# A graph network's first table, filled across setup and the first units of the first stage

**Profiler page.** How to read it: one execution, slowest core, us unless ns; L and a number is a source line. 1 busy time by engine, 2 the same in 40 slices (tenths; PEclk the granted TensorE clock), 3 DMA queues, 4 the chain that set the end, 5 groups by cost and what they waited for, 6 DMA issues and landing times. The chain is left out here.

```text
span 8235.7 us, 145584 instructions
## 1 busy us (share of the span) xinstructions
PE 5767.6 (70%) x31574; PEld 4064.6 (49%) x31574; DVE 5127.7 (62%) x14004; ACT 4322.5 (52%) x10294; POOL 5637.1 (68%) x4923
## 2 busy tenths in 40 slices
PE   0222227777777667777777777888877777799998
PEld 0222225656566545555565555666643333355554
DVE  1222214544444445577787785777777777799999
ACT  0000002234444445568888896888853233377777
POOL 0777777767777776646665664444447777799999
PEclk7555558999999889889999998999989998899999
DMA  9888876779999999988888898999942223244443
GB/s 316 303 286 289 291 256 188 216 234 328 323 329 336 295 199 243 237 251 261 265 266 266 275 280 253 306 307 309 306 144 86 92 94 96 95 147 147 147 147 122
DMA packets 1310955, 1921.00 MB, mean 233 GB/s; under 512 B 169869, under 2 KB 632177, under 8 KB 1310672
## 3 DMA queue, kind: packets, MB, share of 16 engines
q1 hardware_dynamic: 1098502, 1471.88, 52.2%
q0 software_dynamic: 150528, 289.36, 17.3%
q10 hardware_dynamic: 61690, 157.43, 5.2%
HBM read 1036.71 MB, written 929.20 MB: 239 GB/s over the span
## 5 line engine op out<-in xcount | busy, mean ns | idle before, releaser
L670 POOL DMA_INDIRECT hop_raw<-R,idx_g x784 | 847.8, 1081 | 473.6 <-issue 394.1
L679 POOL DMA_INDIRECT T<-hop_rows,idx_s x784 | 848.8, 1083 | 421.2 <-issue 217.7
L1652 POOL DMA_INDIRECT layer_raw<-R,idx_g x392 | 435.6, 1111 | 571.7 <-issue 561.9
L789 PE MATMUL ps<-ident,first_raw 128*128 128x128 f32 x392 | 109.0, 433 | 812.9 <-DMA first_raw<-in_x_dram,idx_g 812.9
L646 POOL DMA_INDIRECT edges_raw<-R,idx_g x392 | 429.6, 1096 | 218.1 <-issue 184.5
L670 POOL DMA_INDIRECT first_raw<-in_x_dram,idx_g x392 | 417.7, 1066 | 225.7 <-issue 123.6
L810 ACT COPY first_xt<-ps 128x512 f32<-128x512 f32 x98 | 57.4, 586 | 974.3 <-PE ps L789 974.3
L2136 POOL TENSOR_TENSOR inv_root<-f_var,minus_half 128x12 f32<-128x12 f32 x204 | 478.5, 2346 | 56.4 <-DVE f_var L2277 56.4
L1881 POOL DMA_INDIRECT s_h<-xa,idx_t x392 | 393.2, 1003 | 178.3 <-issue 127.0
L1890 POOL DMA_INDIRECT T<-att_rows,idx_s x392 | 432.1, 1102 | 119.5 <-issue 117.9
L837 DVE COPY first_rows<-row_place 128x16 f32 (+1 forms) x98 | 17.8, 182 | 791.4 <-PE ps L796 791.4
(11 more groups left out here) (301 smaller groups left out, 20287.6 us busy)
## 6 DMA issues: line engine op xcount, KB each, us to landing
T<-fill SPq DMA_DIRECT2D x196, 512.0 KB
T<-fill ACTq DMA_DIRECT2D x196, 512.0 KB
hop_na<-T SPq DMA_DIRECT2D x392, 256.0 KB
layer_nag<-T SPq DMA_DIRECT2D x196, 512.0 KB
T<-fill ACTq DMA_DIRECT2D x196, 264.0 KB
hop_nag<-T SPq DMA_DIRECT2D x196, 264.0 KB
f_ag<-T SPq DMA_DIRECT2D x196, 264.0 KB
R<-edges_rows SPq DMA_DIRECT2D x196, 256.0 KB, 14.1
```

Source lines behind the costliest of these rows:

```text
L670: nc.gpsimd.indirect_dma_start(raw[:, s, j, :], None, from_table[:, :], bass.IndirectOffsetOnAxis(ap=idx_g[:, s, j:j + 1], axis=0)).then_i ...
L679: nc.gpsimd.indirect_dma_start(to_table[:, :], bass.IndirectOffsetOnAxis(ap=idx_s[:, u % 4, j:j + 1], axis=0), rows_out[:, u % 4, j, :], None,
L1652: nc.gpsimd.indirect_dma_start(raw[:, s, j, :], None, R5[:, :], bass.IndirectOffsetOnAxis(ap=idx_g[:, s, j:j + 1], axis=0)).then_inc(q["ga ...
```

**Timings so far.**

- time, median of 3: 8271.21 us
- the profiled execution's own time: 8237.31 us
- its span: 8235.7 us
- mean granted TensorE clock: 0.877
- GpSimd busy: 5637.1 us, 68%
- TensorE busy: 5767.6 us, 70%
- VectorE busy: 5127.7 us, 62%
- ScalarE busy: 4322.5 us, 52%

**Reference program.**

```python
for layer in (L0, L1, L2, L3):                 # four graph networks, one after the other
    x = _layernorm(x + layer(x, src, dst, ...))
...
# N = 100000 nodes of 128 floats, 50000 edges sorted by dst; the part that bears on the change (L0):
def _sage_conv(x, edge_index, W_l, W_r, b):
    src, dst = (edge_index[0], edge_index[1])
    msg = jnp.take(x, src, axis=0)
    summed = jax.ops.segment_sum(msg, dst, num_segments=n)
    cnt = jax.ops.segment_sum(jnp.ones((src.shape[0],), x.dtype), dst, num_segments=n)
    agg = summed / jnp.maximum(cnt, 1.0)[:, None]
    return agg @ W_l + x @ W_r + b
h = jax.nn.relu(_sage_conv(x, edge_index, W_l1, W_r1, b1))
return _sage_conv(h, edge_index, W_l2, W_r2, b2)
```

**Patch.** T1 is filled by 12 writes in the first setup block, 72 in the second, and 14 behind each of the first eight units of the first stage (112). The wait for all of them moves from the end of the second block to the first scatter. In the first stage the gathered rows, the result rows, the two index buffers and the semaphores of the indirect DMAs get eight slots; the scatter of a unit follows the gather of the unit eight after it; T45 is filled by the ScalarE queue behind the writes of T23; the loop body holds eight units.

```diff
+        SORT_FILLS, MORE_FILLS = 12, 14
+        FIRST_FILLS = N_UNITS - NS * MORE_FILLS
...
-                    with act.Fori(0, N_UNITS // 2) as i:
-                        act.dma_start(unit_rows(T1, i * UNIT), fill1[:, :, :].rearrange("p j f -> p (j f)")).then_inc(s_zero, 16)
+                    with act.Fori(0, SORT_FILLS) as i:
+                        act.dma_start(unit_rows(T1, i * UNIT), fill1[:, :, :].rearrange("p j f -> p (j f)")).then_inc(s_fill, 16)
...
-                    sp.wait_ge(s_zero, 16 * N_UNITS)
...
-                    with act.Fori(N_UNITS // 2, N_UNITS) as i:
+                    with act.Fori(SORT_FILLS, FIRST_FILLS) as i:
...
         def hop_first_phase(x_table, to_table):
...
+            LATE = 8
...
-                raw, xT, agg, mask, out_rows = (several("raw", 4, (G, D)), several("xt", 4), several("agg", 4), several("mask", 4),
-                                                several("rows", 4, (G, T1W)))
+                raw, xT, agg, mask, out_rows = (several("raw", 8, (G, D)), several("xt", 4), several("agg", 4), several("mask", 4),
+                                                several("rows", 8, (G, T1W)))
+                take_from, put_to = several("from", 8, (G,), I32), several("to", 8, (G,), I32)
...
-                    gather_and_scatter(pool, q, raw, out_rows, x_table, to_table, ["tr"], 4)
...
+                                t.passed(q["idx"], s)
+                                t.passed(q["tr"], s - NS)
+                                for j in range(G):
+                                    nc.gpsimd.indirect_dma_start(
+                                        raw[:, s, j, :], None, x_table[:, :],
+                                        bass.IndirectOffsetOnAxis(ap=take_from[:, s, j:j + 1], axis=0)).then_inc(q["gath"][s], 16)
+                            u = s - LATE
+                            if t.valid(u):
+                                if isinstance(t.i, int) and t.i * NS + u == 0:
+                                    pool.wait_ge(s_fill, 16 * N_UNITS)
...
+                                t.passed(q["sidx"], u)
+                                t.passed(q["rows"], u)
+                                for j in range(G):
+                                    nc.gpsimd.indirect_dma_start(
+                                        to_table[:, :], bass.IndirectOffsetOnAxis(ap=put_to[:, u % NS, j:j + 1], axis=0),
...
-                            for k in range(2):
-                                sp.dma_start(unit_rows(T45, t.i * (NS * UNIT) + (2 * s + k) * UNIT), fill45[:, :]).then_inc(s_zero, 16)
...
+                                if isinstance(t.i, int) and t.i == 0:
+                                    with act.Fori(FIRST_FILLS + s * MORE_FILLS, FIRST_FILLS + (s + 1) * MORE_FILLS) as i:
+                                        act.dma_start(unit_rows(T1, i * UNIT), fill1[:, :, :].rearrange("p j f -> p (j f)")).then_inc(s_fill, 16)
+                                for table, fill in ((T23, fill23), (T45, fill45)):
+                                    for k in range(2):
+                                        act.dma_start(unit_rows(table, t.i * (2 * NS * UNIT) + (2 * s + k) * UNIT), fill[:, :]).then_inc(s_zero, 16)
```

More of the change, by code:

```diff
@@ L139, in build, with take @@
         row_dma_pool = [[sems(f"row_moved{k}", ES), [0] * ES] for k in range(6)]
-        pool_dma_pool = [[sems(f"pool_moved{k}", ES), [0] * ES] for k in range(2)]
-        def take(units, names, dmas=(), row_dmas=(), pool_dmas=()):
+        pool_dma_pool = [[sems(f"pool_moved{k}", NS), [0] * NS] for k in range(2)]
+        def take(units, names, dmas=(), row_dmas=(), pool_dmas=(), pool_slots=ES):
             q = {}
@@ L149, in take @@
                 steps[k][1] += units
-            for pool, pairs in ((dma_pool, dmas), (row_dma_pool, row_dmas), (pool_dma_pool, pool_dmas)):
+            for pool, pairs, slots in ((dma_pool, dmas, NS), (row_dma_pool, row_dmas, ES), (pool_dma_pool, pool_dmas, pool_slots)):
                 for k, (name, by) in enumerate(pairs):
-                    q[name] = Steps(pool[k][0], pool[k][1], by)
-                    slots = len(pool[k][0])
-                    pool[k][1] = [before + by * in_slot(units, slots, slot) for slot, before in enumerate(pool[k][1])]
+                    q[name] = Steps(pool[k][0][0:slots], list(pool[k][1][0:slots]), by)
+                    for slot in range(slots):
+                        pool[k][1][slot] += by * in_slot(units, slots, slot)
             return q
@@ L256, in build @@
         fill45 = early.enter_context(nc.sbuf_tensor("fill45", [P, G * 2 * D], F32))
-        s_zero = sem("s_zero")
+        s_zero, s_fill = sem("s_zero"), sem("s_fill")
+        SORT_FILLS, MORE_FILLS = 12, 14
+        FIRST_FILLS = N_UNITS - NS * MORE_FILLS
         LINES = 125
@@ L743, in hop_first_phase @@
         def hop_first_phase(x_table, to_table):
-            q = take(E_UNITS, ["idx", "tr", "cp", "scan", "post", "sidx", "rows"], [], [("keep", 16), ("saved", 16)], [("gath", 64), ("scat", 64)])
+            q = take(E_UNITS, ["idx", "tr", "cp", "scan", "post", "sidx", "rows"], [], [("keep", 16), ("saved", 16)], [("gath", 64), ("scat", 64)], NS)
+            LATE = 8
             with ExitStack() as sub:
@@ L755, in _, with body @@
                 def _(pool):
-                    gather_and_scatter(pool, q, raw, out_rows, x_table, to_table, ["tr"], 4)
+                    limit = pool.to_reg(bound)
+                    def body(t):
+                        for s in range(NS):
+                            t.value(q["idx"], s)
+                            t.value(q["tr"], s - NS)
+                            t.value(q["sidx"], s - LATE)
+                            t.value(q["rows"], s - LATE)
+                        for s in range(NS):
+                            if t.valid(s):
+                                pool.wait_ge(s_tp, 4)
+                                t.passed(q["idx"], s)
[8 more added lines that the diff above has]
+                                    pool.wait_ge(s_fill, 16 * N_UNITS)
+                                pool.wait_ge(s_tp, 4)
+                                t.passed(q["sidx"], u)
[3 more added lines that the diff above has]
+                                        to_table[:, :], bass.IndirectOffsetOnAxis(ap=put_to[:, u % NS, j:j + 1], axis=0),
+                                        out_rows[:, u % NS, j, :], None,
+                                        bounds_check=limit, oob_is_err=False).then_inc(q["scat"][u], 16)
+                    turns(pool, NS, E_UNITS, body, lag=LATE)
+                    for s in range(NS):
+                        pool.wait_ge(q["scat"][s], q["scat"].base[s] + 64 * in_slot(E_UNITS, NS, s))
                 @block.sync
@@ L763, in body @@
                     def body(t):
-                        for s in range(ES):
+                        for s in range(NS):
                             u = s - 4
@@ L771, in body @@
                             t.passed(q["scan"], s - 4)
-                            sp.dma_start(mask[:, s, :], keep_row[bass.ds(t.row(s, UNIT), UNIT)].partition_broadcast(P)).then_inc(q["keep"][s], 16)
-                            for k in range(2):
-                                sp.dma_start(unit_rows(T45, t.i * (NS * UNIT) + (2 * s + k) * UNIT), fill45[:, :]).then_inc(s_zero, 16)
-                    turns(sp, ES, E_UNITS, body, lag=4)
-                    sp.wait_ge(s_zero, 16 * (3 * N_UNITS + 4))
+                            sp.dma_start(mask[:, s % 4, :], keep_row[bass.ds(t.row(s, UNIT), UNIT)].partition_broadcast(P)).then_inc(q["keep"][s], 16)
+                    turns(sp, NS, E_UNITS, body, lag=4)
+                    sp.wait_ge(s_zero, 16 * (2 * N_UNITS + 4))
                     for s in range(ES):
@@ L798, in body @@
                                 last.then_inc(q["post"][u], 1)
-                    turns(pe, ES, E_UNITS, body, lag=2)
+                    turns(pe, NS, E_UNITS, body, lag=2)
                 @block.scalar
@@ L809, in body @@
                                 t.passed(q["saved"], s - 4)
[L810 to L814, removed]
+                                nc.scalar.copy(xT[:, s % 4, :], ps[s % 2][:, :]).then_inc(q["cp"][s], 1)
+                                if isinstance(t.i, int) and t.i == 0:
+                                    with act.Fori(FIRST_FILLS + s * MORE_FILLS, FIRST_FILLS + (s + 1) * MORE_FILLS) as i:
+                                        act.dma_start(unit_rows(T1, i * UNIT), fill1[:, :, :].rearrange("p j f -> p (j f)")).then_inc(s_fill, 16)
+                                for table, fill in ((T23, fill23), (T45, fill45)):
+                                    for k in range(2):
+                                        act.dma_start(unit_rows(table, t.i * (2 * NS * UNIT) + (2 * s + k) * UNIT), fill[:, :]).then_inc(s_zero, 16)
+                    turns(act, NS, E_UNITS, body)
                 @block.vector
@@ L818, in body @@
```

(16 more changed lines are left out.)

**After the run.** Change in run time: -0.66%.

The kernel after takes 8209.52 us (median of five, 8198.87 to 8229.63) against 8271.63 us before (8259.81 to 8277.99): 62 us less by the medians. The ratio of the two kernels' executions is 0.9934, with a 95% interval of 0.9923 to 0.9945, which is 55 us less.

A forecast was written before the change was run, and what follows sets the result against it. GpSimd's issue of indirect DMAs was taken to bound the first stage; T1 full at 253 us, 20 us past the 233 us break-even, put at 16 us for lost overlaps, gave 8287 us, 8 times in 10 between 8262 and 8308.

The forecast's parts named there:

- a kernel faster by over 0.2%: Whole kernel: the outcome of a gain over 0.2%, chance 0.12, against 0.40 within 0.2% and 0.48 slower.
- GpSimd's indirect DMAs set the pace of the first stage: First stage: gathers and scatters take about 1053 us of GpSimd and nearly nothing else stops them, so eight slots gain nothing.
- the stage ends when T1 is full plus the groups still to come: First stage: its end is the T1 fill plus remaining gathers and scatters; nine gather groups done earlier gain 50 us.
- T1 was forecast full at 253 us: First stage: the last T1 fill lands after seven units and 14 us, 108 + 131 + 14 = 253 us.
- the 233 us at which the change would gain nothing: First stage: break-even end of the T1 fill, from 183 us before and 50 us gained by early gathers.
- The start of the stage: End of setup: 72 fills take until 95 us, and the first stage starts there.
- the first copy: First stage: its first copy comes 13 us after the stage starts, at 108 us.
- a unit with its fills: First eight units of the first stage: fills of 11 and 5 us plus 2 us of other traffic, 18 to 19 us.
- these parts together cost 16 us: First stage: T1 full 20 us past break-even, put at 16 us because a few GpSimd overlaps with scans fall away.
- everything behind that stage was taken to run as before: Later stages: no term was given for them; the first stage's 16 us stood for the whole difference.
- The way named as the strongest to the other side: Setup and first units: fills at 401 GB/s throughout, setup ten us shorter, T1 full at 225 us, kernel 8263 us.

**Why the prediction was right or wrong.**

The main cause of the gain of 62 us is not in the part that was changed. Eight unrolled units instead of four made VectorE's instruction stream 109 instructions longer, and that moved the loop of the second hop stage, hundreds of lines further on, within the 128-instruction blocks in which code is fetched. That stage went from 1493.1 to 1433.8 us. With 108 instructions that do nothing added to VectorE alone in the kernel before, ahead of its later loops, it took 1442.3 us and the whole kernel 0.9916 of its time (0.9899 to 0.9932); with VectorE's code in the kernel after moved back by 18 added instructions, it took 1497.3 us, and the kernel 1.0021 (1.0011 to 1.0030).

The prediction, 8287 us with a range down to 8262, had the wrong sign; a kernel faster by over 0.2% had been given a chance of 0.12. Step by step:

- That GpSimd's indirect DMAs set the pace of the first stage, so that eight slots have no stall to remove, held: gathers and scatters were busy for 417.7 and 392.6 us before, for 423.1 and 391.9 us after, and before, 241.6 us of GpSimd's idle time inside the stage are its own issue and 2 us anything else. After, the first units, which ScalarE's fills hold up, add 47 us of waits for VectorE's index rows and 43.2 us for T1; these 90 us outweigh the 83 us by which the stage starts sooner.
- That the stage ends when T1 is full plus the groups still to come held in form: T1 was forecast full at 253 us and the first scatter went at 247.9 us, 15 us past the 233 us at which the change would gain nothing, where 20 had been forecast. The start of the stage was put at 95 us and came at 99.6; the first copy at 108 and came at 109.7; a unit with its fills at 18 to 19 us and took 17.3 us (138.2 us from the first copy to the ninth, at 247.96 us, for eight units).
- That these parts together cost 16 us held, though 4 of the 20 us had been taken off by a guess: with the later code of all engines moved back by added waits, VectorE's to its old place within the blocks, the changed kernel took 1.0017 of the time before (1.0007 to 1.0027), which is 14 us, and with VectorE's code alone moved back 1.0021, which is 17 us.
- The step that failed is the one that took the 16 us of the first stage for the whole difference: everything behind that stage was taken to run as before. The term that was missing is about -69 to -79 us: the 55 to 62 us of gain plus the 14 to 17 us that the change itself costs. Of it 59 us are seen in the second hop stage (47 to 65 us between any trace with the one place of the loop and any with the other). Where the rest lies is not shown. The source of the later stages is the same, but not the place of their code.
- The way named as the strongest to the other side, T1 full at 225 us by faster fills and a shorter setup, with 8263 us, was not what happened: T1 was full only 5 us sooner than forecast.

The mechanism, as far as it is shown: the loop has 309 instructions of 64 bytes and touches four blocks of 8 KB both before and after, and is fetched again in every turn, 97 and 103 instruction packets in 1100 us. Each turn has a stop at the jump back and one at the first block boundary; in each of the 20 stops at the boundary of the trace before, one of these packets starts. VectorE's waits from 3800 to 4800 us, before (total, times, longest):

```profile
DVE idx_g L692 <- issue: 44.4, 17, 3.1
DVE hop_mrs L1543 <- issue: 34.8, 9, 4.5
DVE hop_mrs L1543 <- ACT hop_nout L731: 23.7, 7, 4.0
DVE hop_mrs L1543 <- ACT hop_msd L726: 2.9, 1, 2.9
```

And after:

```profile
DVE idx_g L693 <- issue: 54.6, 19, 3.9
DVE hop_nz L1617 <- issue: 26.2, 18, 2.2
```

By these, the stop at the jump took 2.6 us a turn before (44.4 us in 17) and 2.9 us after (54.6 in 19); the one at the boundary 3.6 us before and 1.5 us after (26.2 in 18). The 3.6 us are the 17 stops ahead of the same instruction, 61.4 us in all, of which the profile puts 34.8 us down to issue and the rest to operations of ScalarE; the stop is there in every turn. Before, only 11 instructions of about 0.6 us run between the two; after, 30 instructions of some 3 us, and the second stop is 2.1 us shorter. That the second fetch runs on meanwhile is a reading of this, not shown apart. The sum goes from 6.2 to 4.3 us a turn, 40 us in the 21 turns of the loop. With 63 instructions added to VectorE, where both stops are gone, the stage takes 134.7 us less, 6.4 us for each of the 21 turns. The other 19 of the 59 us were not measured alone. What the traces show is that the stops reach the loads: from 3800 to 4800 us SyncE, which issues them, pauses for over 5 us 17 times before, 158 us in all, 13 times after, 80 us in all, and never where both stops are gone; its longest waits there are for TensorE, and TensorE's are for VectorE.

The Trainium skill, "Runtime: NRT & Kernel Launch", section "Instruction fetch mechanics", says that a taken branch whose target is outside the current window of two pages makes the engine wait for a fetch. By that rule, the traces agree: VectorE stops for 2.6 us at the jump back while the loop is fetched anew, and not at all once it is not. The same section gives blocks of 16 KiB, 256 instructions. Here the measurement differs for VectorE and decides: its packets are 8.2 KB each (the 50 packets of the other instruction queue are of 16 KB, and which engine they serve is not shown), and the effect repeats after about 128 instructions, since with 127 added the time was 1.0008 (0.9998 to 1.0018) and with 63 added 0.9822 (0.9803 to 0.9840).

**What to carry to other kernels.**

When a change alters how many instructions an engine has ahead of a long loop, the loop may move across the blocks in which code is fetched, and its time moves with it, in stages that the diff does not touch: here by 59 us, about four times what the change itself did. Measure the change with the later code at its old place before crediting it (add waits that are long satisfied to the engine whose code has moved, behind its last work of the changed stage); look for stops on "issue" at the head of a loop, and for the packets of the instruction queue in that window. Where a loop is fetched in every turn, some added instructions that make it touch one block less are worth trying: 63 on VectorE brought this kernel 1.8%, more than the whole change.

**What the runs showed of the hardware.**

- A loop of VectorE of 309 instructions was fetched anew in every turn when it touched four blocks of 128 instructions, and never when it touched three: 97 packets of instructions in 1100 us against 8. That both stops vanish was not expected; 1400 to 1435 us had been forecast for the stage, and it took 1358.4.
- Stops of 2.6 and 3.6 us of one engine in a turn of about 58 us kept the DMA engines from being full: their share was 0.88 with both, 0.94 with the shorter ones, and 1.00 with none.
- One stage, the second edge stage, took 637.4 us in one trace and 652.2 to 663.1 us in seven others of these kernels. A difference of 20 us between two single traces is not yet an effect of a change.
